# fp32r score stacks with two heads side by side in the array's row halves, and a four-bank score ring

**Profiler page.** The page is one execution under the profiler, slowest core; times in us unless marked ns, Lnnn a source line. Parts: engine busy times, 40 slices in busy tenths (PEclk is TensorE's granted clock), DMA queues, the critical chain, the costliest instruction groups (busy, mean ns, idle before and its releaser), DMA issues.

```text
span 617.4 us, 8369 instructions
## 1 busy us (share of the span) xinstructions
PE 536.8 (87%) x2715; PEld 302.3 (49%) x2715; DVE 365.4 (59%) x645; ACT 250.1 (41%) x440; POOL 133.5 (22%) x120
## 2 busy tenths in 40 slices
PE   4999268088999889999999899999998999988896
PEld 3766146031344467744344677333466753225684
DVE  2444247086695667787865577777637777822322
ACT  2556232022565421156644311657513137672311
POOL 2211341140123002232220122324011220010231
PEclk9999668565899999999999899999999999999799
DMA  9996432980001494010018910100199001000001
GB/s 326 390 372 219 109 130 84 148 126 2 0 3 53 130 130 48 1 36 1 26 36 159 124 13 1 35 1 1 51 153 102 1 0 35 3 0 1 0 1 34
DMA packets 37511, 47.53 MB, mean 77 GB/s; under 512 B 6448, under 2 KB 34864, under 8 KB 35440
## 3 DMA queue, kind: packets, MB, share of 16 engines
q1 hardware_dynamic: 36912, 46.45, 33.7%
q0 software_dynamic: 576, 0.79, 0.5%
HBM read 37.62 MB, written 9.44 MB: 76 GB/s over the span
## 4 chain that ended last, share of the span: by engine, by line
PE 67%; DVE 12%; DMA 10%; issue 4%; SPq 3%; ACT 2%; POOL 1%; DVEq 0%; POOLq 0%; ACTq 0%
PE ps L635 10%; PE ps L734 10%; PE ps L660 9%; PE ps L650 8%; DMA kst<-qk_scr 5%; PE ps L739 5%; PE ps L484 5%; PE ps L716 4%; DVE negmax L1012 3%; PE ps L495 3%; PE ps L720 2%; DMA qk_scr<-ks 2%; ACT probs L833 2%; PE ps L602 1%; PE ps L670 1%
## 5 line engine op out<-in xcount | busy, mean ns | idle before, releaser
L1012 DVE TENSOR_REDUCE negmax<-ps 128x1 f32<-128x512 f32 x256 | 163.4, 685 | 66.7 <-PE ps L635 65.2
L833 ACT ACTIVATE probs<-ps 128x512 f32<-128x512 f32 x256 | 140.3, 597 | 110.1 <-PE ps L650 109.0
L635 PE MATMUL ps<-kst,qst 96*128 96x512 bf16 x256 | 99.2, 416 | 27.1 <-DMA kst<-qk_scr 21.1
L650 PE MATMUL ps<-qst,kst 98*128 98x512 bf16 x256 | 92.9, 393 | 7.0 <-ACT probs L833 4.6
L660 PE MATMUL ps<-probs,vaug 128*32 128x512 f32 x512 | 69.6, 616 | 3.8 <-ACT probs L833 3.8
L1199 POOL TENSOR_TENSOR acts<-act,acts 128x512 fp32r<-128x512 f32 x32 | 41.2, 1286 | 126.9 <-DVE acts L1088 126.9
L846 ACT ACTIVATE sg<-ps 128x512 f32<-128x512 f32 x32 | 19.1, 598 | 110.3 <-PE ps L739 110.3
L650 PEld LDWEIGHTS ps<-qst,kst 98*128 98x128 bf16 x256 | 23.4, 99 | 80.8 <-ACT probs L833 65.6
L635 PEld LDWEIGHTS ps<-kst,qst 96*128 96x128 bf16 x256 | 22.3, 100 | 73.9 <-DVE negmax L1012 36.7
L1086 DVE TENSOR_TENSOR act<-ps,sg 128x512 f32<-128x512 f32 x32 | 22.1, 692 | 34.3 <-PE ps L739 34.3
L734 PE MATMUL ps<-ys,gw 128*128 128x512 f32 x128 | 40.7, 440 | 1.7 <-ACT ys L825 1.7
(11 more groups left out here) (154 smaller groups left out, 706.5 us busy)
## 6 DMA issues: line engine op xcount, KB each, us to landing
dd_in<-in_L_cond_Wdd SPq DMA_DIRECT2D x8, 1024.0 KB, 7.2
dd_in<-in_L_cond_Wdu SPq DMA_DIRECT2D x8, 1024.0 KB, 7.6
qst<-qk_scr SPq DMA_DIRECT2D x48, 128.0 KB, 8.7
kst<-qk_scr SPq DMA_DIRECT2D x48, 128.0 KB, 12.3
qk_scr<-qs SPq DMA_DIRECT2D x4, 768.0 KB, 3.7
qk_scr<-ks SPq DMA_DIRECT2D x4, 768.0 KB, 4.6
xnat<-in_x SPq DMA_DIRECT2D x4, 512.0 KB, 5.8
out<-onat SPq DMA_DIRECT2D x4, 512.0 KB, 3.0
```

The lines of the kernel that those rows point to most:

```text
L635: pe.matmul(ps[:, bank, :], qst[0:KMAX, h, t * P:(t + 1) * P], kst[0:KMAX, h, :], start=True, stop=True).then_inc(max_ready, 1)
L650: pe.matmul(ps[:, 4 + t % 2, :], kst[0:KALL, 4 * g + j, kt * P:(kt + 1) * P], qst[0:KALL, 4 * g + j, :], start=True, stop=True).then_inc(s ...
L833: nc.scalar.activation(probs[:, s % NPR, j, :], ps[:, 4 + t % 2, :], ACT.Exp, scale=SCALE).then_inc(exp_done, 1)
L1012: nc.vector.tensor_reduce(negmax[:, h, t:t + 1], ps[:, bank, :], AX_X, ALU.max, negate=True).then_inc(max_read, 1)
```

**Starting point.**

| what | value |
|---|---|
| median of 3 runs | 618.97 us (617.3 to 619.33) |
| the profiled execution's own time | 619.2 us, its span 617.4 us |
| busy: PE, PEld, DVE, ACT, POOL | 87%, 49%, 59%, 41%, 22% |
| chain that ended last | PE 67%, DVE 12%, DMA 10% |
| chain's DMA: load of the k stack, store of k | 5.1%, 2.2% |
| mean maximum (reading 512 columns of a bank, DVE) | 685 ns, x256 |
| mean score matmul, either orientation | 393 and 416 ns, x256 each |
| DMAs into the k stack | x48, 128 KB each, median 12.3 us to landing |

**Computes.**

```python
# x: (4, 512, 256); hidden width of the feed-forward part 1024
x = x + relu(x @ (Wd + dWd(cond)).T + bd) @ (Wu + dWu(cond)).T + bu
n = gamma(t) * rmsnorm(x) + beta(t)
q, k, v = heads(n @ Wq.T), heads(n @ Wk.T), heads(n @ Wv.T)      # 16 heads of 16
p = softmax(0.25 * q @ k.T)                                      # 512 x 512 for each head
x = x + a(t) * (p @ v) @ Wo.T
m = gamma2(t) * rmsnorm(x) + beta2(t)
x = x + a2(t) * ((silu(m @ gate.T) * (m @ hidden.T)) @ out_w.T + out_b)
```

**Patch.** q and k are kept as two fp32r parts (high and low) in place of three bf16 parts. The stack of a head has 48 rows (50 with the maxima) in place of 96 (98), and a pair of heads shares the array: one in rows 0 to 49, the other in rows 64 to 113. A unit of the maxima, and of the scores, is now two matmuls into two neighbouring banks, read by one DVE or ACT instruction of 1024 columns; the scores turn over four banks (two slots of two), and the maxima in the attention steps have one slot of two banks. The PE-based turning of the softmax denominators (`den`, `rec`) becomes two 32x32-block DVE transposes. q and k are made by halves of the heads (`qk0`, `qk1`) and stored and stacked by halves, in fewer DMAs of 32 or 16 rows with longer contiguous runs. The banks left to the front shrink to one (bank 2), so its double products (`xT`, `up`, `result`) go one after the other.

```diff
-        Q_PARTS, K_PARTS = (0, 0, 1, 1, 0, 2), (0, 1, 0, 1, 2, 0)
-        KMAX, KALL = 6 * DH, 6 * DH + 2
-        kst = place("kst", [P, NH, L], BF16)
+        KMAX, KALL, NPAIR = 3 * DH, 3 * DH + 2, NH // 2
+        kst = place("kst", [P, NPAIR, L], F32R)
...
-        LEAD, UNITS, STEPS = 30, 4, 4 * G
+        STEPS, NUNIT, PER_TURN = 4 * G, NT * NPAIR, 2 * NT
+        BEF_UNITS = (1, 2) + (2,) * FC
+        STEP_UNITS = (2,) * 5 + (1,) * (STEPS - 5)
...
+        MAX_BANKS = ((0, 1), (3, 4))
...
-        IN_ATT = {4: ["moved", "xT"], 5: ["xcopy"], 6: ["xsplit"], 8: ["down"], 9: ["relu"], 11: ["up"], 12: ["resid"],
-                  13: ["squares"], 15: ["sum"], 16: ["rroot"], 18: ["rows"], 19: ["scale"], 20: ["affine"], 21: ["split"],
-                  23: ["q"], 24: ["qsplit"], 25: ["k"], 27: ["ksplit"]}
+        IN_ATT = {4: ["moved", "xT0"], 5: ["xcopy0"], 6: ["xT1"], 7: ["xcopy1", "xsplit"], 10: ["down"], 11: ["relu"],
+                  13: ["up0", "resid0"], 14: ["up1"], 15: ["resid1", "squares"], 18: ["sum"], 19: ["rroot"], 20: ["rows"],
+                  21: ["scale", "affine", "split"], 24: ["qk0"], 25: ["qksplit0"], 26: ["qk1"], 27: ["qksplit1"]}
...
+        MID = ["bank_left", "uturn3", "outp0", "unorm3", "outp1", "outp2", "outp3", "va0", "va1",
+               "xtwo", "vcopy0", "back_sum", "va2", "va3", "before0", "vcopy1", "back_rows", "back_low", "before1"]
+        for f in range(FC):
+            MID += [f"gate{f}", f"hid{f}", f"before{f + 2}"]
+        MID += ["step0", "ffn_out", "result0", "step1", "result1"]
...
                 def stack(f, w, half):
-                    sp.wait_ge(parts_stored[w], 16 * f + 16)
-                    for slot, part in enumerate(parts):
-                        src = qk_scr[w, part, half * P:(half + 1) * P].rearrange("(h d) l -> d h l", d=DH)
-                        sp.dma_start(st[DH * slot:DH * slot + DH, heads], src).then_inc(stack_loaded[half], 16)
+                    pairs = slice(half * HH // 2, half * HH // 2 + HH // 2)
+                    for slot, n, part in ((0, 2, 0), (2, 1, 1 - w)):
+                        for e in range(2):
+                            if w == 0:
+                                src = qk_scr[w, part:part + 1, e, :, pairs].broadcast_to([n, DH, HH // 2, L])
+                            else:
+                                src = qk_scr[w, part:part + n, e, :, pairs]
+                            row = 64 * e + DH * slot
+                            sp.dma_start((qst, kst)[w][row:row + DH * n, pairs].bitcast(F32), src).then_inc(stack_loaded[half], 16)
...
-                    pe.matmul(ps[:, bank, :], qst[0:KMAX, h, t * P:(t + 1) * P], kst[0:KMAX, h, :],
-                              start=True, stop=True).then_inc(max_ready, 1)
+                    for e in range(2):
+                        rows = slice(64 * e, 64 * e + KMAX)
+                        mm = pe.matmul(ps[:, banks[e], :], qst[rows, p, t * P:(t + 1) * P], kst[rows, p, :], start=True, stop=True)
+                    mm.then_inc(max_ready, 1)
...
+                def scores(b, s, i):
...
+                    n = 2 * s + i
+                    if n >= 2:
+                        pe.wait_ge(exp_done, 32 * b + n - 1)
+                    for e in range(2):
+                        rows = slice(64 * e, 64 * e + KALL)
+                        mm = pe.matmul(ps[:, 3 + 2 * i + e, :], kst[rows, 2 * g + i, kt * P:(kt + 1) * P], qst[rows, 2 * g + i, :],
+                                       start=True, stop=True)
+                    mm.then_inc(score_ready, 1)
...
                 def step(b, s, at_half=lambda h: None, found=None):
-                    for j in range(4):
-                        score(b, s, j)
-                        for entry in found[j:j + 1] if j < 3 else found[3:]:
-                            maxima(b, entry)
-                        if j == 1 and s >= 1:
-                            values(b, s - 1)
-                        if j % 2:
-                            at_half(2 * s + j // 2)
+                    scores(b, s, 0)
+                    for entry in found[:1]:
+                        entry_in_step(b, entry)
+                    scores(b, s, 1)
+                    for entry in found[1:]:
+                        entry_in_step(b, entry)
+                    if s >= 1:
+                        values(b, s - 1)
+                    at_half(2 * s)
+                    at_half(2 * s + 1)
...
-                    nc.scalar.activation(probs[:, s % NPR, j, :], ps[:, 4 + t % 2, :], ACT.Exp, scale=SCALE).then_inc(exp_done, 1)
+                    nc.scalar.activation(probs[:, s % NPR, 2 * i:2 * i + 2, :], ps[:, 3 + 2 * i:5 + 2 * i, :], ACT.Exp,
+                                         scale=SCALE).then_inc(exp_done, 1)
...
-                        nc.vector.tensor_reduce(negmax[:, h, t:t + 1], ps[:, bank, :], AX_X, ALU.max, negate=True).then_inc(max_read, 1)
+                        src = ps[:, banks[0]:banks[0] + 2, :]
+                        nc.vector.tensor_reduce(negmax[:, p // 2, :, p % 2, t], src, AX_X, ALU.max, negate=True).then_inc(max_read, 1)
...
+                def s_uturn(b, g):
+                    dve.wait_ge(pv_done, STEPS * b + 4 * g + 4)
+                    nc.vector.transpose(ut[:].rearrange("p n c -> p (n c)"), ps[:, 7, :]).then_inc(u_turned, 1)
+
+                def s_unorm(b, g):
...
+                    nc.vector.reciprocal(rden[:], ut[:, :, DH]).then_inc(rden_ready, 1)
...
+                    nc.vector.tensor_tensor(ut[:, :, 0:DH], ut[:, :, 0:DH], rden[:].unsqueeze(2).broadcast_to([P, L // 32, DH]),
+                                            ALU.mult).then_inc(u_scaled, 1)
...
+                    nc.vector.transpose(u[:], ut[:].rearrange("p n c -> p (n c)")).then_inc(u_back, 1)
...
-                        nc.vector.tensor_copy(part[:, 0, m, :], ps[:, 2 * (1 - w) + m, :]).then_inc(qk_b0, 1)
-                        nc.vector.tensor_tensor(rest[:, m, :], ps[:, 2 * (1 - w) + m, :], part[:, 0, m, :], ALU.subtract).then_inc(qk_r1, 1)
-                        nc.vector.tensor_copy(part[:, 1, m, :], rest[:, m, :]).then_inc(qk_b1, 1)
-                        nc.vector.tensor_tensor(part[:, 2, m, :], rest[:, m, :], part[:, 1, m, :], ALU.subtract).then_inc(qk_b2, 1)
+                        nc.vector.tensor_copy(part[:, 0, m, :], src).then_inc(qk_hi, 1)
+                        nc.vector.tensor_tensor(part[:, 1, m, :], src, part[:, 0, m, :], ALU.subtract).then_inc(qk_lo, 1)
```

More of the change, by code:

```diff
@@ L256, in cvec @@
             return conds[:, kind, bass.ds(2 * b + c, 1)]
-        LEAD, UNITS, STEPS = 30, 4, 4 * G
[L262 to L276, removed]
-        NENT = len(number)
[L278 to L284, removed]
+        STEPS, NUNIT, PER_TURN = 4 * G, NT * NPAIR, 2 * NT
@@ new lines, in adapter_block_kernel, with table @@
+        BEF_UNITS = (1, 2) + (2,) * FC
+        STEP_UNITS = (2,) * 5 + (1,) * (STEPS - 5)
+        def table():
+            chunks, m = [], 0
+            for n in BEF_UNITS + STEP_UNITS:
+                found = []
+                for _ in range(n):
+                    if m < NUNIT:
+                        found.append(("unit", m))
+                    if m >= PER_TURN and m % PER_TURN == 0 and m // PER_TURN <= G:
+                        found.append(("turn", m // PER_TURN - 1))
+                    m += 1
+                chunks.append(found)
+            return chunks[:len(BEF_UNITS)], chunks[len(BEF_UNITS):]
@@ new lines, in adapter_block_kernel, with slot_of @@
+        BEFORE, IN_STEP = table()
+        NBEF = len(BEFORE)
+        number = {e: i for i, e in enumerate(e for found in BEFORE + IN_STEP for e in found)}
+        NENT = len(number)
+        assert NENT == NUNIT + G
+        MAX_BANKS = ((0, 1), (3, 4))
+        TURNED = next(i for i in range(NBEF) if ("turn", 0) in BEFORE[i]) + 1
+        def slot_of(i, k, first):
+            return 0 if first and i >= TURNED + 2 else k % 2
+        BEF_SLOTS = [slot_of(i, k, False) for i in range(NBEF) for k in range(len(BEFORE[i]))]
@@ L286, in adapter_block_kernel, with reader_before @@
+        LAST_SIDE = max(n for n, side in enumerate(BEF_SLOTS) if side)
+        def reader_before(i, k, first):
+            n = number[BEFORE[i][k]]
+            slots = [slot_of(j, l, first) for j in range(NBEF) for l in range(len(BEFORE[j]))]
+            return max((j + 1 for j in range(n) if slots[j] == slots[n]), default=0)
         C38 = 3.0 / 8.0
         AHEAD = 2
-        IN_ATT = {4: ["moved", "xT"], 5: ["xcopy"], 6: ["xsplit"], 8: ["down"], 9: ["relu"], 11: ["up"], 12: ["resid"],
-                  13: ["squares"], 15: ["sum"], 16: ["rroot"], 18: ["rows"], 19: ["scale"], 20: ["affine"], 21: ["split"],
-                  23: ["q"], 24: ["qsplit"], 25: ["k"], 27: ["ksplit"]}
@@ L295, in adapter_block_kernel @@
[L295 to L301, removed]
@@ new lines, in adapter_block_kernel @@
+        for g in range(G - 1):
```

(179 more changed lines are left out.)

215 lines of the change are left out of this document (79 added, 136 removed).

**Effect.** Run time went up by 22.7%.

The changed kernel takes 759.79 us (median of 4 runs, 757.13 to 762.93), the kernel before 619.15 us (median of 4): 1.227 times as long, 95% interval 1.221 to 1.234. The profiled execution took 757.13 us with a span of 755.3.

A forecast was written before the change was run, and what follows sets the result against it. Attention was taken as bound by PE's order and the PE-ACT hand-over; terms of -13, -36, -8, -6 and -8 us sum to -71, with 11 given back, for 559 us, range 538 to 588.

The forecast's parts named there:

- the first element's chain waits on split, store and load: First element's start: its chain waits on split, store and load of the stacks; halves and fewer DMAs may give -8 us.
- an attention step takes about 2.25 us: Attention: ACT 2.07 us a step, PE 1.7; 15 steps 34 us in the last element (-13), 44 in others (-12 each).
- 2 us less pass behind attention: From attention to first gate product, read as 17.5 us: denominator without two PE turns saves 2 us, four times (-8).
- fewer passes for maxima give 2 us in each feed-forward part: Three feed-forward parts: fewer passes for maxima give perhaps -2 us each (-6).
- the granted clock falls: Attention: PE less busy, so half clock doubles its PE time, some 20 us an element, about 640 us; slower overall 0.06.
- given back 11: Whole sum: 11 us returned for stalls on the single front bank and the doubled fp32r weight loads.

**Why the prediction was wrong.**

The forecast was 559 us, 60 less than before; measured are 759.79, 141 more.

The main cause is the way the new stack transfers are cut. The store of q and k has 4 pairs as its outermost length, and two thirds of the load's bytes have 2 slots. While stores alone ran, the DMA share over the 16 engines was 0.25, four sixteenths, where before, at the same place, it was 0.88; the store on the chain took 12 us in place of 4.6, the load 22.6 in place of 11. With the same bytes cut so that 32 or 16 rows are outermost, the store took 2.2 us and the load 9.0, and the kernel 649.0 us: 111 of the 141 us. With the loads alone cut so it took 691.2 us, with the stores alone 718.2 (one time each). The Trainium skill states the rule, in "DMA: Bandwidth & Descriptors", section "Why a DMA increments its semaphore by 16 and not by 1": the number of engines is the largest up to 16 that divides the slowest dimension longer than one of both patterns; its "Rules for kernel authors" name a leading broadcast of few copies as an example of what confines a transfer. By that rule the stores have four engines, and this trace agrees with 0.25 and four packets at once.

Point by point:

- That the first element's chain waits on split, store and load, and that halves and fewer DMAs may give 8 us. This is the step that failed. It took the number of transfers and their length as what sets their time and did not ask how each is shared out. For the other three elements it had no term at all, though there too the load was on the chain before in two of three, and ended just as PE came to need it (PE was busy 12.85 of the 15 us around it). In the changed kernel PE waited 87.0 us for the k stack in four waits, the longest 25.1, where before it was 21.1 in four; in the first element it waited another 24.4 us for the maxima's rows, which SP could issue only behind a slow store and a slow load. Even with the transfers cut wide the 8 us did not come: the first maximum began at 120.2 us (122.1 before), but the first product with v at 158.7 (151.1 before), with the reductions of 1024 columns between them.
- That an attention step takes about 2.25 us, so 15 steps 34 us in the last element and 44 with the front of the next. A pair was priced at 0.23 us, which holds within a row of pairs (0.24) but not for its first (0.43 to 0.50), and the wait was left out. Two pairs of maxima in a step share one slot of two banks, so PE, which works in order, stands behind a 1.24 us reduction: with the transfers cut wide PE waited 60.2 us in all for reductions of the maxima, 8.3 before. With the transfers cut wide, an element's 15 steps with the front took 55.4 us (56.2 before), and the last element's 42.4 (47.2 before). Where no maxima are left, late in the last element, two steps take 3.97 us, 1.98 each and below the forecast:

```profile
577.93 1.00 PE ps L685 x8
...
581.90 1.00 PE ps L685 x8
```

With the reductions in the steps shortened to a quarter of the keys as well, the 15 steps took 50.8 and 37.2 us, and the kernel 620.0 (one time).

- That 2 us less pass behind attention, of 17.5, without the two PE turns of the denominator. The 17.5 us are a wrong reading: gate and hidden products stand on one line of the kernel, and the row at 467.98 us is the first hidden product. The gate (gw) began at 465.26, 14.8 us behind the last product with v:

```profile
465.26 1.39 PE L734 MATMUL ps<-ys,gw 128*128 128x512 f32 x4
...
467.62 1.28 PE L734 MATMUL ps<-ys,hw 128*128 128x512 f32 x4
```

Over the four elements it was 15.8, 15.3, 14.8 and 16.0 us before and, with the transfers cut wide, 15.2, 15.1, 15.1 and 13.4: about 3 us in all in place of 8, nearly all of it in the last element.

- That fewer passes for maxima give 2 us in each feed-forward part. They gave nothing: with wide transfers a chunk took 5.04 us (5.05 before). Two pairs took 0.66 us and the gate's first four products behind them 1.14 in place of 0.93, together as much as four passes of 0.22 before. At the part's end the last output chunk now stands behind the first attention step and its maxima, and gate to first product with v took 54.9 us, 46.7 before; over the three such stretches 27.6 us more.
- That the granted clock falls, the strongest way named to the other side, with about 640 us. It fell, to 0.50 in the first attention steps, and nearly doubled PE's times there (1.86 us for products that take 1.00). But in the changed kernel it was not the main cause: with the transfers alone mended, the mean clock went from 0.798 to 0.863 (0.927 before) and the time down by 111 us. That 649.0 lies near 640 is no support for this way: there the whole of attention was to run at half clock, and in the third element's, from 418 to 475 us, the clock was back at 1.00 from 442 us on. How much of the last 30 us is the clock was not separated.

Between the 620.0 us with wide transfers and short maxima and the forecast lie 61 us. By the starts in its trace about 33 of them are the stretches from the gate to the next first product with v (27 longer than before, where 6 less were forecast), 19 the attention steps, 13 the first element's start and 5 the part behind attention; the forecast had given back 11. Open is what of this goes to the clock in the first steps, what to the reductions of the feed-forward part and what to front work that adds in full to a step.

**What to carry to other kernels.**

Before a transfer is reshaped into fewer and longer pieces, read its outermost length on both sides: that, not bytes or count, may set how many DMA engines carry it, and the DMA share in the stage table beside the transfer shows it (0.25 was four of sixteen here). A wider instruction on the reading engine needs twice the banks for the same number of slots; with one slot, the producer's in-order queue waits out every read, whatever the busy shares say. When a load ends just as its reader comes, it has no slack, and any change to it is a term of the sum. And where one line of a kernel stands for two products, read from the names which of them a row is.

**What the runs showed of the hardware.**

Two heads of 48 rows in the array's halves do run side by side. In the chain of the changed kernel, amid other work at full clock:

```profile
230.72 0.24 PE ps L654 x2
```

That is two fp32r products of 512 columns in 0.24 us, where one bf16 product took 0.22 before. The first pair of a row took 0.43 to 0.50 us at full clock.

A slow transfer also holds the queue that issues it. One store held SP's queue in the changed kernel for 17.5 us; here, from the timeline, are four more, two to a row, of which one took 8.72 us to issue and one 9.05 (start us, us, engine, line, operation):

```profile
268.76 9.35 SPq L392 DMA_DIRECT2D qk_scr<-qs  x2
278.22 11.72 SPq L392 DMA_DIRECT2D qk_scr<-ks  x2
```

With both transfers cut wide, stores took 0.33 to 1.0 us each to issue.

More engines did not shorten the load by their number. An 8 KB packet of a stack load took 0.31 us while two to four packets were under way (the changed kernel, 270 to 290 us) and 1.00 us with 16 or more (the loads alone cut wide, 242 to 250 us) (medians). So the load took 8.9 us in place of 22.6, 2.5 times faster and not eight times. What the packets then wait for, no run shows.

And the granted clock fell after a short stand: with both transfers cut wide, PE was busy 6.4 of 12 us at the turn to attention and had 0.50 in the next 12.
